# Token copies by engines and a projection spread through the first scan, in a four-layer image block on one core

### What is the reference?

```python
xn = (xf - mu) * jax.lax.rsqrt(var + 1e-05) * ln_w + ln_b       # channel norm of every token
...
xin, z = jnp.split(xn @ W_in.T, 2, axis=-1)
u = jax.nn.silu(causal_conv_of_4_taps(xin) + conv_b)
dt, Bm, Cm = jnp.split(u @ W_xproj.T, [dt_rank, dt_rank + d_state], axis=-1)
delta = jax.nn.softplus(dt @ W_dt.T + b_dt)
...
    dA = jnp.exp(d_t[..., None] * A)                             # 64 inner channels x 16 states
    h = dA * h + (d_t * u_t)[..., None] * B_t[:, None, :]
    y = jnp.einsum('bdn,bn->bd', h, C_t)
...
y = (y + u * D) * jax.nn.silu(z)
out = y @ W_out.T
```

### What does the change do?

The channel norm's last step (scale and offset) moves from ScalarE to VectorE, and the first 2,048 tokens are copied into XN by VectorE (two of four shifts) and GpSimd (the other two), 512 tokens at a time, in place of 6 DMAs on SyncE's queue and 2 on ScalarE's. Ahead of the scan stay u and z of the whole image, and delta and B, C of chunk 0 with the first part of chunk 1's; the rest of chunks 1 to 3 comes in turns between the steps of the scan, one chunk ahead, through PSUM banks 6 and 7. The Exp that makes dA then writes to SBUF (`dAs`) instead of those banks. Every pair keeps its scanned states in a buffer of its own (`states`), and the next chunk's scan takes its first value from there, so the copy to `carry` goes. In 11 of the 32 steps GpSimd, not VectorE, multiplies state and C, from a copy of C that ScalarE makes in SBUF. GpSimd also takes a chunk's last bf16 part (`first_low`) and delta times u (`first_du`).

```diff
+        def copy_tokens(ops, n, shifts, signal):
             for j in shifts:
-                engine.dma_start(XN[32 * j:32 * j + 32, 0, k * CHUNK + 3 - j:(k + 1) * CHUNK + 3 - j],
-                                 g[0:32, k * CHUNK:(k + 1) * CHUNK]).then_inc(xn_part[k], 16)
+                ops.tensor_copy(XN[32 * j:32 * j + 32, 0, n * BANK + 3 - j:(n + 1) * BANK + 3 - j],
+                                g[0:32, n * BANK:(n + 1) * BANK]).then_inc(signal, 1)
...
+        def norm_gpsimd(pool):
+            pool.wait_ge(ln["zeroed"], 1)
+            for n in range(4):
+                pool.wait_ge(ln["xn_ready"], n + 1)
+                copy_tokens(nc.gpsimd, n, (0, 1), xn_pool)
 
...
 
-            def affine(n):
-                if n == 0:
-                    act.wait_ge(ln["zeroed"], 1)
-                act.wait_ge(ln["normed"], n + 1)
-                nc.scalar.activation(g[:, n * BANK:(n + 1) * BANK], sq_part(n), ACT.Identity, bias=V(V_LNB), scale=V(V_LNW)
-                                     ).then_inc(ln["xn_ready"], 1)
-
-            square(0), square(1), inverse(0), square(2), inverse(1), affine(0), square(3), affine(1), inverse(2), inverse(3)
-            affine(2), affine(3)
-            act.wait_ge(ln["xn_ready"], 4)
-            load_part(act, 1, (2, 3))
+            square(0), square(1), inverse(0), square(2), inverse(1), square(3), inverse(2), inverse(3)
 
...
@@ -712,7 +705,10 @@
 
             for n in range(4):
                 v.wait_ge(ln["rstd_done"], n + 1)
-                nc.vector.tensor_tensor(sq_part(n), PS[:, n, :], sq_part(n), ALU.mult).then_inc(ln["normed"], 1)
+                tell(v, nc.vector.tensor_tensor(sq_part(n), PS[:, n, :], sq_part(n), ALU.mult), ln["normed"], n + 1)
+                tell(v, nc.vector.tensor_scalar(g[:, n * BANK:(n + 1) * BANK], sq_part(n), V(V_LNW), V(V_LNB), ALU.mult, ALU.add),
+                     ln["xn_ready"], n + 1)
+                copy_tokens(nc.vector, n, (2, 3), xn_vector)
...
+        log_tmp = XN[:, 1, :]
+        prodg = sb("prodg", [P, TAPS, 4, C])
+
+        def got_chunk(k):
+            return got_flat[:, k * CHUNK:(k + 1) * CHUNK]
+
+        coef_flat = coef[:, :, :, :].rearrange("p g t k -> p (g t k)")
+        log_first = [got_chunk(0), got_chunk(1)]
         Bs = [chunk_buffer(1), chunk_buffer(2)]
-        dBu = [chunk_buffer(8), got_flat[:, L:L + CHUNK]]
+        Cs = [got_chunk(3), g[:, 0:CHUNK]]
+        dBu = [chunk_buffer(8), got_chunk(4), chunk_buffer(5)]
         dus = [chunk_buffer(0), chunk_buffer(4)]
-        prodg = sb("prodg", [P, TAPS, 4, C])
+        dAs = [chunk_buffer(3), got_chunk(2)]
+        states = [G3_0[:, k * CHUNK:(k + 1) * CHUNK] for k in range(4)] + [
+            UZ[:, L + HALF + k * CHUNK:L + HALF + (k + 1) * CHUNK] for k in range(2)] + [
+            coef_flat[:, k * CHUNK:(k + 1) * CHUNK] for k in range(2)]
+        left_over = prodg[:, :, :, :].rearrange("p t k c -> p (t k c)")[0:DI, 0:CHUNK]
 
         COL = TAPS * C
         colgs = [g[:, k * COL:(k + 1) * COL] for k in range(SLOTS)]
...
+        def first_middle(act, c):
+            act.wait_ge(pr["r_read"], c + 1)
+            nc.scalar.activation(parts[0:DI, c * CHUNK:(c + 1) * CHUNK], left_over, ACT.Copy).then_inc(pr["mid_done"], 1)
+
...
+        def first_left(v, c, bank):
+            v.wait_ge(pr["hi_done"], c + 1)
+            if c:
+                v.wait_ge(pr["parts_ready"], c)
+            nc.vector.tensor_tensor(left_over, banks(bank, 2, slice(0, DI)), parts[0:DI, c * CHUNK:(c + 1) * CHUNK],
+                                    ALU.subtract).then_inc(pr["r_read"], 1)
+
+        def first_low(engine, ops, c):
+            part = parts[0:32, c * CHUNK:(c + 1) * CHUNK]
+            engine.wait_ge(pr["mid_done"], c + 1)
+            ops.tensor_tensor(part, left_over[0:32, :], part, ALU.subtract).then_inc(pr["parts_ready"], 1)
+
+        def first_clamp(v, c, bank):
+            v.wait_ge(pr["dt_psum"], c + 1)
+            nc.vector.tensor_scalar(log_first[c % 2], banks(bank, 2), V(V_BDT), 20.0, ALU.add, ALU.min).then_inc(pr["clamp_done"], 1)
+
+        def first_softplus(v, c, bank):
+            v.wait_ge(pr["log_done"], c + 1)
+            nc.vector.scalar_tensor_tensor(dl[:, c * CHUNK:(c + 1) * CHUNK], banks(bank, 2), V(V_BDT), log_first[c % 2],
+                                           ALU.add, ALU.max).then_inc(pr["delta_ready"], 1)
...
+            pe.wait_ge(pr["u_done"], 2)
+            first_delta(pe, 0, 4)
+            pe.wait_ge(ln["normed"], 4)
+            first_b_and_c(pe, 0, 2)
+            for n in range(3, 8):
+                u_bank(n)
+                z_chunk(pe, 0, c, U_BANKS[c])
+            pe.wait_ge(pr["r_read"], 1)
+            first_b_and_c(pe, 1, 2)
+            pe.wait_ge(pr["z_done"], 4)
+            first_delta(pe, 1, 6)
+            broadcast(pe, 0, 0, 0, 0, (pr["parts_ready"], 1))
+            broadcast(pe, 0, 0, 1, 2, (pr["r_read"], 2))
             broadcast(pe, 0, 1, 0, 0, (sc["b_used"], 2))
-            broadcast(pe, 0, 0, 1, 2, (pr["r_read"], 4))
             broadcast(pe, 0, 2, 0, 0, (sc["b_used"], 3))
-            pe.wait_ge(pr["parts_ready"], 4)
 
...
+            first_high(act, 0, 2)
+            silu_u(4), silu_u(5)
+            first_middle(act, 0)
+            silu_u(6), silu_u(7)
             for c in range(NCHUNK):
-                silu_u(2 * c), silu_u(2 * c + 1)
-                if c:
-                    high(c - 1)
                 silu_z(c)
-                if 0 < c < NCHUNK - 1:
-                    middle(c - 1)
             nc.scalar.preload_act_table_set("natural_log_exp_and_others")
             softplus_exp(act, 0), softplus_log(act, 0)
-            middle(2)
+            first_high(act, 1, 2)
             copy_b(act, 0)
-            high(3)
-            softplus_exp(act, 1), softplus_log(act, 1)
-            middle(3)
 
...
-            left(3), low(2), preactivation(3), low(3)
+            first_clamp(v, 0, 4)
+            first_left(v, 0, 2)
+            first_low(v, nc.vector, 0)
+            first_softplus(v, 0, 4)
+            first_du(v, nc.vector, 0)
+            first_left(v, 1, 2)
+            first_clamp(v, 1, 6)
 
...
 
 
         LAST = NCHUNK * PAIRS
+        POOL_C = ((0, 2, 4), (0, 2, 4), (0, 4), (0, 2, 4))
...
         def helped_tensor(pe, c):
 
             for j in range(PAIRS):
                 s = c * PAIRS + j
                 if s + 1 < LAST:
-                    broadcast(pe, c, j + 1, 1, 2, (sc["hc_done"], s + 2))
+                    wait_c_read(pe, s)
+                    broadcast(pe, c, j + 1, 1, 2, None)
                 if s + 3 < LAST:
                     broadcast(pe, c, j + 3, 0, 0, (sc["b_used"], s + 4))
                 if j == 0:
                     start_y(pe, c, c)
-                add_states(pe, c, j)
+                if s in ON_DVE:
+                    add_first(pe, s)
+                if j >= 2 and s - 2 in ON_POOL:
+                    add_first(pe, s - 2)
+                if j == 3 and c + 2 < NCHUNK:
+                    pe.wait_ge(pr["delta_ready"], c + 2)
+                    first_b_and_c(pe, c + 2, 6)
+                if j == 7 and c + 2 < NCHUNK:
+                    pe.wait_ge(pr["r_read"], c + 3)
+                    first_delta(pe, c + 2, 6)
                 if c == NCHUNK - 1 and j in (5, 6):
...
+        def copy_c(act, s):
+            k = ON_POOL.index(s)
+            act.wait_ge(sc["c_psum"], s + 1)
+            if k >= 2:
+                act.wait_ge(sc["y_done"], added(ON_POOL[k - 2]))
+            elif k == 1:
+                for of in (xn_in[0][1], xn_in[1][0], xn_in[1][1]):
+                    act.wait_ge(of, 16 * 4)
+            nc.scalar.activation(Cs[k % 2], banks(2, 2), ACT.Copy).then_inc(c_copied[0], 1)
+
         def helped_scalar(act, c):
             act.wait_ge(pr["delta_ready"], c + 1)
             for j in range(PAIRS):
                 s = c * PAIRS + j
-                act.wait_ge(sc["h_done"], s + 2)
-                nc.scalar.activation(banks(6, 2), dl[:, c * CHUNK:(c + 1) * CHUNK], ACT.Exp,
+                act.wait_ge(sc["h_done"], s + 1)
+                nc.scalar.activation(dAs[s % 2], dl[:, c * CHUNK:(c + 1) * CHUNK], ACT.Exp,
                                      scale=negA[:, j:j + 1]).then_inc(sc["exp_done"], 1)
-                if c < 2 and j == 4:
-                    softplus_exp(act, c + 2)
-                if c < 2 and j == 5:
-                    softplus_log(act, c + 2)
                 if s + 1 < LAST:
                     copy_b(act, s + 1)
+                if j and s - 1 in ON_POOL:
+                    copy_c(act, s - 1)
+                if c == 0 and j == 0:
+                    first_middle(act, 1)
+                if c + 1 < NCHUNK and j == 2:
+                    softplus_exp(act, c + 1), softplus_log(act, c + 1)
+                if c + 2 < NCHUNK and j == 5:
+                    first_high(act, c + 2, 6)
+                if c + 2 < NCHUNK and j == 7:
```

(192 more changed lines are left out.)

17 lines of the change are left out of this document (1 added, 16 removed).

### What did one profiled run look like?

How to read it: one execution, slowest core, us unless ns; L and a number is a source line. 1 busy time by engine, 2 the same in 40 slices (tenths; PEclk the granted TensorE clock), 3 DMA queues, 4 the chain that set the end, 5 groups by cost and what they waited for, 6 DMA issues and landing times.

```text
span 965.6 us, 8631 instructions
## 1 busy us (share of the span) xinstructions
PE 751.2 (78%) x2526; PEld 344.1 (36%) x2527; DVE 827.4 (86%) x1200; ACT 377.3 (39%) x530; POOL 578.8 (60%) x536
## 2 busy tenths in 40 slices
PE   3445958577777878589677897859289999999997
PEld 1122423111111225245333453424245544444443
DVE  4889845799899588899998989984999999999796
ACT  1130156655454446211111111101087668776730
POOL 1000200377664177777777777777777777777775
PEclk9765989787789988556666565657578999999899
DMA  5000018000000321121221222226484665554532
GB/s 128 0 0 1 0 37 174 4 0 1 0 1 0 79 65 50 49 53 47 52 52 49 52 52 52 52 73 163 95 199 118 150 149 131 138 132 117 117 75 60
DMA packets 33173, 66.71 MB, mean 69 GB/s; under 512 B 12432, under 2 KB 13712, under 8 KB 32144
## 3 DMA queue, kind: packets, MB, share of 16 engines
q1 hardware_dynamic: 17056, 32.92, 15.1%
q0 software_dynamic: 15360, 31.49, 12.7%
q10 hardware_dynamic: 720, 1.86, 0.9%
HBM read 54.95 MB, written 3.67 MB: 61 GB/s over the span
## 4 chain that ended last, share of the span: by engine, by line
DVE 37%; PE 20%; POOL 16%; issue 9%; ACT 2%; DMA 1%; DVEq 1%; POOLq 0%; SPq 0%; ACTq 0%
POOL got L826 15%; DVE scratch L1297 6%; DVE scratch L1375 5%; PE PS L1717 5%; PE PS L862 3%; DVE scratch L1703 3%; DVE PS L1294 3%; DVE scratch L1382 3%; DVE prodg L837 2%; PE PS L1250 2%; PE PS L1500 2%; PE PS L1235 2%; DVE scratch L1302 2%; DVE prodg L842 1%; DVE XN L1703 1%
## 5 line engine op out<-in xcount | busy, mean ns | idle before, releaser
L826 POOL DMA_INDIRECT got<-corner_table,idx_slot x405 | 395.3, 976 | 123.4 <-issue 119.8
L1235 PE MATMUL PS<-parts,selb 96*128 96x512 bf16 (+1 forms) x256 | 103.7, 521 | 91.4 <-DVE scratch L1297 41.9
L1717 PE MATMUL PS<-scratch,UZ 128*128 128x512 f32 (+1 forms) x288 | 135.6, 621 | 2.9 <-DVE scratch L1703 2.9
L862 PE MATMUL PS<-ln_g,w 128*128 128x32 f32 x576 | 108.7, 358 | 0.0
L862 PEld LDWEIGHTS PS<-ln_g,w 128*128 128x128 f32 x576 | 106.3, 285 | 0.0
L826 POOL DMA_INDIRECT got<-corner_table,idx_all x75 | 77.8, 1037 | 35.2 <-issue 21.7
L1250 PE MATMUL PS<-scratch,wt 128*64 128x512 f32 x256 | 97.6, 853 | 1.2 <-DVE scratch L1382 1.2
L868 ACT ACTIVATE G<-PS 128x32 f32 (+1 forms) x32 | 6.2, 195 | 231.2 <-PE PS L862 231.1
L1235 PEld LDWEIGHTS PS<-parts,selb 96*128 96x128 bf16 x256 | 20.0, 111 | 205.7 <-DVE scratch L1297 59.5
L1695 ACT ACTIVATE scratch<-UZ,knot 128x512 f32<-128x512 f32 (+1 forms) x128 | 81.6, 708 | 0.4
L1351 POOL TENSOR_TENSOR scratch<-scratch 128x1024 f32<-128x1024 f32 x16 | 37.6, 2351 | 71.0 <-DVE scratch L1366 48.5
(11 more groups left out here) (357 smaller groups left out, 1303.1 us busy)
## 6 DMA issues: line engine op xcount, KB each, us to landing
UZ<-dense_rows SPq DMA_DIRECT2D x24, 512.0 KB, 5.7
got<-corner_table,idx_slot POOLq DMA_INDIRECT x405, 2.8
UZ<-dense_rows SPq DMA_DIRECT2D x96, 64.0 KB, 2.3
XN<-ln_g SPq DMA_DIRECT2D x6, 256.0 KB, 5.9
got<-corner_table,idx_all POOLq DMA_INDIRECT x75
X<-in_x SPq DMA_DIRECT2D x4, 256.0 KB, 5.0
corner_table<-scratch SPq DMA_DIRECT2D x2, 512.0 KB, 5.1
UZ<-scratch SPq DMA_DIRECT2D x4, 256.0 KB, 4.2
```

Of the source, the lines that this page charges most:

```text
L826: pool.indirect_dma_start(got[:, slot, tap, :, :].rearrange("p k c -> p (k c)"), None, tables[b], bass.IndirectOffsetOnAxis(ap=index[:, ta ...
L862: last = nc.tensor.matmul(group_psum(slot), w3[:, t, :], colgs[slot][:, t * C:t * C + C], start=False, stop=(t == n - 1))
L1235: last = nc.tensor.matmul(PS[:, first + n, :], selb[:, which, j, :], parts[:, bass.ds(i * CHUNK + n * BANK, BANK)], start=True, stop=True)
L1717: last = nc.tensor.matmul(PS[:, n % 4, :], steps[rows, j, :, :].rearrange("p b c -> p (b c)"), ramps[k][rows, j, :], start=(j == 0), stop= ...
```

### What were the times without the change?

| | |
|---|---|
| time, median of 3 (lowest to highest) | 970.76 us (969.50 to 970.99) |
| the profiled execution: its time, its span | 967.44 us, 965.6 us |
| busy in the span: DVE (VectorE) | 827.4 us, 86% |
| PE (TensorE) | 751.2 us, 78% |
| POOL (GpSimd) | 578.8 us, 60% |
| ACT (ScalarE) | 377.3 us, 39% |
| 147 to 185 us (projection of image 0): DVE, ACT, PE, POOL | 23.31, 25.68, 30.42, 3.27 us |
| 220 to 252 us (a chunk of the first scan): DVE, ACT, PE, POOL | 29.59, 18.74, 24.48, 23.54 us |

### What was predicted before the run?

The prediction took VectorE's scans and GpSimd's operations, excluding each other, to bound the scan: 116 plus 75 us, 191 us from about 163 to 353, 41 us later than 312.6, hence 1010 us, between 988 and 1026.

### Did it help?

The kernel now needs 3.7% more time.

The changed kernel took 1007.16 us (median of 4 runs, 1003.14 to 1007.38) against 970.13 us of the kernel before beside it: ratio 1.0373, 95% interval 1.0344 to 1.0402, some 37 us slower. The profiled spans are 1001.3 and 965.6 us; the profiled execution of the changed kernel (1003.14 us) is the fastest of its four.

What follows compares the result with a forecast made beforehand.

Steps and rivals of the forecast that it cites:

- The sum for the scan: In the scan: 49 GpSimd operations (116 us) and 32 scans (75 us) one after the other, 191 us, ending 41 us later.
- Ahead of the scan the gain: From the norm to the first scan: u about 6 us earlier, less VectorE work, first scan near 165 us, some 18 us saved.
- The rival: In the scan: scans run beside GpSimd as before, VectorE needs about 119 us, gain some 25 us, 945 us; faster given 0.15.

### Why was the prediction right?

- The forecast was 1010 us, and 1007.16 were measured, against 970.13 before. The main cause of the slowdown is one operand. The change moved dA, the scan's first input, from PSUM to SBUF, and a VectorE scan with two SBUF inputs and a GpSimd operation on SBUF data do not run at the same time: one of them waits for the other's end. That move alone, made in the kernel before, took it from 966.40 to 1010.68 us; the changed kernel with dA back in PSUM took 957.61. This was predicted from a subtract of VectorE with two SBUF inputs (1.20 us alone, 2.22 beside a GpSimd product), and it holds for the scan: 32 scans grew from 75.18 to 130.26 us of busy time, 32 GpSimd products with B from 76.33 to 103.89. The Trainium skill ("SBUF — State Buffer", Who interferes with whom and Summary: rules for kernel authors) says that a VectorE instruction with two SBUF inputs contends with a GpSimd instruction that reads SBUF, and that the one that issues second fully blocks. The trace agrees on the blocking, with a scan of 2.35 us alone that took 11.04. It does not agree on the order: that scan's record begins at 174.28 us, and three of the four GpSimd operations that ran ahead of it begin later (176.23, 178.55 and 180.84).

- The sum for the scan was good but for two misses that nearly cancelled, which is luck. Foreseen was GpSimd's first product near 163 us, then 49 GpSimd operations of 2.36 us and 32 scans of 2.35 one after the other, 191 us, to an end at 353. The product came at 167.31 and the end at 352.16: 184.9 us. The start was 4 us late. The stretch was 6 us shorter, since the hand-over is a little cheaper than the sum: an instruction that had waited ended about 2.15 us after the other engine's, 0.20 less than its own 2.35. With 24 scans and 25 GpSimd operations that waited, this makes 10 us (an estimate from these records); times in which neither a scan nor a GpSimd operation ran take part of it back.

- Ahead of the scan the gain was mis-sized. The forecast counted on some 18 us, with GpSimd's first product near 163 us, from the earlier tokens and the shorter work of VectorE; the product came at 167.31 and the first scan at 169.70 instead of 185.36, 15.7 us. The forecast took the DMA that landed at 147.5 us for the tokens' last. It was the last one of the first 1,024 tokens; in the kernel before, the DMAs of the second half were only issued from 148.43 us on, and the change leaves these as they are. The copies by engines did bring the first matmul from 147.61 to 139.59. Then ScalarE was idle 5.73 us before the silu at 153.03, because TensorE did delta and B and C of chunk 0 (146.37 to 152.13) ahead of the matmul on the last tokens that the engines copy; and the second half of the tokens, by DMAs, could not begin before 153.02. With all products with C on VectorE, TensorE stood idle 3.90 us for those DMAs. Neither wait was in the sum; what each of them costs was not tested.

- Moving 11 of 32 products with C to GpSimd, meant to relieve VectorE, was a cost as predicted: with them back on VectorE the stage shrank from 182.5 to 159.9 us, 22.5 us for 11 operations, 2.05 us each, against 2.36 in the forecast.

- The rival (a gain of 25 us if nothing excluded) can be judged only in part. The changed kernel with dA in PSUM has no exclusion, but one buffer for dA instead of two. It was 8.8 us faster than the kernel before, not 25, and its stage took 131.4 us, not 119, though VectorE was busy only 110.4 us of it. VectorE was idle 8.8 us before scans until GpSimd's product was done and 7.7 us until ScalarE's Exp was, which in turn waits for the scan ahead of it. How much less a second dA buffer in PSUM would take was not measured.

- Behind the scan little changed: the stage's end is 39.6 us later, the span 35.7. The 4 us between them were not followed further.

### What carries over to other kernels?

Before an operand of a VectorE instruction moves from PSUM to SBUF, count the SBUF tensor inputs that the instruction then has, and ask whether GpSimd works on SBUF data in the same stretch: with two such inputs their times added up here instead of overlapping, and 11 products handed to GpSimd as help lengthened the stage by 22.5 us. Here the trace of the unchanged kernel showed it already, in a record of either engine that is longer than its neighbours of the same shape (2.22 us against 1.20 of a VectorE subtract, 3.44 against 2.36 of a GpSimd product). PSUM banks given to the operand that a long instruction streams can be worth more than double-buffering it in SBUF: here one buffer in PSUM instead of two in SBUF took 45 us off.

### What did the runs show of the hardware?

- The turns are not fair. A scan that waited saw four GpSimd operations pass in a row (2.12, 2.35, 2.33 and 2.33 us) and its record grew to 11.04 us; with the products of C on VectorE one still took 8.80. When GpSimd has its next operation ready, VectorE's waiting scan does not always come in between; most of the other scans that waited did so for one operation only. Nor do record starts within 0.05 us of each other tell who goes first: with dA moved to SBUF in the kernel before, a scan whose record began at 228.10 waited for a product whose record began at 228.14.
- The record of the waiting instruction starts as soon as its inputs are there (the scan of 11.04 us at 174.28, its last input at 174.19, GpSimd busy until 183.17), so its length includes the wait and the engine counts as busy: VectorE's 87% in the changed kernel hides some 55 us (130.26 - 75.18) in which the scans only waited.
- Fewer partitions hardly make the other engine's wait shorter: GpSimd's last bf16 part, on 32 partitions by 1,024, took 2.12 us where nothing held it up, close to the 2.35 of a product on 128.
- An input in PSUM took VectorE out of it: its products of state and C, with C in PSUM, took 1.22 us each in the changed kernel, all 21 of them, as in the kernel before, while the scans between them waited.
